# Two layers on one core: the query/key stage reordered into a pipeline by groups, and an orthogonalisation with shorter first and last rounds

**Profile.** The page is one execution under the profiler, slowest core; times in us unless marked ns, Lnnn a source line. Parts: engine busy times, 40 slices in busy tenths (PEclk is TensorE's granted clock), DMA queues, the critical chain, the costliest instruction groups (busy, mean ns, idle before and its releaser), DMA issues.

```text
span 1445.6 us, 16560 instructions
## 1 busy us (share of the span) xinstructions
PE 1162.2 (80%) x4825; PEld 691.3 (48%) x4825; DVE 943.4 (65%) x2037; ACT 447.0 (31%) x844; POOL 507.3 (35%) x461
## 2 busy tenths in 40 slices
PE   3899999914756744899999889999988997399990
PEld 2444444402435522455555645555565665277770
DVE  5788888775679798576677466776744665323324
ACT  3544544235333322121221322121233232233340
POOL 4778888932235247200000000000000466245551
PEclk9899999966978775899999999999999998599995
DMA  4311222000000004100019000000000112434415
GB/s 136 109 57 57 73 68 77 7 0 1 1 0 0 1 7 165 40 22 15 22 51 382 15 8 22 15 22 16 6 15 7 47 50 70 124 88 126 111 46 184
DMA packets 60188, 81.82 MB, mean 57 GB/s; under 512 B 8620, under 2 KB 34622, under 8 KB 59617
## 3 DMA queue, kind: packets, MB, share of 16 engines
q1 hardware_dynamic: 55201, 72.54, 16.0%
q0 software_dynamic: 4672, 8.55, 1.9%
q10 hardware_dynamic: 256, 0.03, 0.0%
HBM read 33.77 MB, written 31.99 MB: 45 GB/s over the span
## 4 chain that ended last, share of the span: by engine, by line
PE 64%; DVE 18%; issue 7%; POOL 4%; ACT 4%; DMA 2%; SPq 1%; DVEq 0%; POOLq 0%; ACTq 0%
PE banks L1516 45%; PE banks L1405 7%; PE banks L1551 2%; PE banks L1337 2%; PE banks L1338 2%; PE banks L1493 1%; DVE arena L1990 1%; DVE X L1878 1%; PE banks L1346 1%; DVE arena L682 1%; POOL arena L936 1%; DVE arena L1798 1%; DVE q_small L649 1%; ACT XN L1158 1%; POOL arena L943 1%
## 5 line engine op out<-in xcount | busy, mean ns | idle before, releaser
L1516 PE MATMUL banks<-arena 128*128 128x128 f32 (+4 forms) x1516 | 392.2, 397 | 7.6 <-DVE arena L2084 4.5
L1516 PEld LDWEIGHTS banks<-arena 128*128 128x128 f32 (+1 forms) x1516 | 209.4, 191 | 89.3 <-issue 61.5
L1405 PE MATMUL banks<-arena,ident 128*128 128x512 f32 x368 | 172.7, 601 | 10.8 <-DVE arena L1829 9.8
L1022 POOL IOTA arena<- 128x32 f32 x1 | 0.2, 204 | 508.5 <-DVE ttt_val_w L2091 508.5
L2029 DVE TENSOR_TENSOR arena<-banks,arena 128x512 f32<-128x512 f32 x64 | 44.3, 692 | 133.2 <-ACT arena L1228 133.2
L936 POOL TENSOR_TENSOR arena<-arena 128x512 f32<-128x512 f32 x96 | 112.2, 1194 | 14.8 <-ACT arena L1095 14.8
L1054 POOL DMA_INDIRECT expert_out_scratch<-arena x80 | 80.5, 1006 | 97.0 <-DVE arena L2286 76.0
L1405 PEld LDWEIGHTS banks<-arena,ident 128*128 128x128 f32 x368 | 67.1, 192 | 87.5 <-issue 64.4
L1829 DVE TENSOR_TENSOR arena<-arena,banks 128x512 f32<-128x512 f32 x152 | 96.2, 676 | 0.5 <-PE banks L1405 0.5
L1231 ACT ACTIVATE arena<-banks 128x512 f32<-128x512 f32 x64 | 38.2, 597 | 145.4 <-PE banks L1551 145.4
L943 POOL TENSOR_TENSOR arena<-arena 128x512 f32<-128x512 f32 x64 | 81.3, 1271 | 5.0
(11 more groups left out here) (316 smaller groups left out, 2145.3 us busy)
## 6 DMA issues: line engine op xcount, KB each, us to landing
arena<-arena SPq DMA_DIRECT2D x64, 224.0 KB
arena<-expert_in_scratch SPq DMA_DIRECT2D x16, 580.5 KB
expert_in_scratch<-arena SPq DMA_DIRECT2D x4, 1225.5 KB
expert_in_scratch<-arena SPq DMA_DIRECT2D x5, 967.5 KB
arena<-kT_scratch SPq DMA_DIRECT2D x16, 256.0 KB, 2.7
arena<-k_scratch SPq DMA_DIRECT2D x16, 256.0 KB, 2.7
arena<-in_L_ffn_W_dram SPq DMA_DIRECT2D x16, 256.0 KB, 3.1
arena<-expert_out_scratch SPq DMA_DIRECT2D x8, 512.0 KB, 7.1
```

The lines of the kernel that those rows point to most:

```text
L1405: m = nc.tensor.matmul(bank[ACC[b % 2]][:], ident[:], src, start=first, stop=last)
L1516: return nc.tensor.matmul(out_, lhsT, rhs, start=start, stop=stop)
```

**Starting point.**

- time of three runs: 1448.94, 1450.80, 1450.99 us; median 1450.80
- profiled execution: 1447.38 us, of which the traced span is 1445.6
- busy in the span: PE 1162.2 (80%), DVE 943.4 (65%), POOL 507.3 (35%), ACT 447.0 (31%)
- mean granted clock of PE: 0.912 of full speed

**Reference program.**

```python
def _newton_schulz(G, iters=5):
    a, b, c = (3.4445, -4.775, 2.0315)
    X = G / (jnp.linalg.norm(G) + 1e-07)
    ...
    for _ in range(iters):
        A = X @ X.T
        X = a * X + (b * A + c * (A @ A)) @ X
    ...
qkv = x @ qkv_w + qkv_b
q, k, v = jnp.split(qkv, 3, axis=-1)
...
q = q / (jnp.linalg.norm(q, axis=-1, keepdims=True) + 1e-06) * qn_scale + qn_bias
k = k / (jnp.linalg.norm(k, axis=-1, keepdims=True) + 1e-06) * kn_scale + kn_bias
...
def loss_fn(p):
    h = jax.nn.swish(k_ttt @ p['gate']) * (k_ttt @ p['val'])
    pred = h @ p['proj']
    return jnp.mean((pred - v_ttt) ** 2)
for _ in range(TTT_STEPS):
    grads = jax.grad(loss_fn)(theta)
    theta = {kk: _muon_update(theta[kk], grads[kk]) for kk in theta}
h_q = jax.nn.swish(q_ttt @ theta['gate']) * (q_ttt @ theta['val'])
o = h_q @ theta['proj'] @ proj_w + proj_b
```

**Patch.** The query/key stage becomes one loop over groups on every engine, written out in full. In round i, PE projects group i, transposes the scaled queries and keys of group i-3, and turns the keys of group i-4 back into rows; DVE adds the bias for group i and takes norms and scales of group i-2; ACT normalises group i+1, copies transposes, takes the roots of group i-1, squares group i, copies out the turned keys and queries of group i-3 and the turned-back keys of group i-4. Scale and bias of queries and keys are applied by ACT in the copies after the transposes, where they are one number for each partition; four copies on DVE, four transposes on PE and one more copy prepare these numbers (`affine`). POOL keeps the sums of squares only. Keys as rows come from a second transpose (`turn_k_back`). The transposes have one bank each (0, 1, 6, 7) in place of two. SP stores turned keys and queries of group g and row keys of group g-1, and issues the loads of the first two groups of keys before it stores the last group's row keys. POOL's bias add waits for all stores.

In the orthogonalisation DVE copies the gradients and their transposes out, PE's sum for the norm goes behind the transposes, the rounds are written out, the first round takes M = B without a product, and the last one makes no AB and no next A. PE waits for `Wp_` only at the first product that reads it.

```diff
# SP
+            def save(dram, staged, ready, saved, g):
+                sp.wait_ge(ready.sem, ready.at(g + 1))
+                sp.dma_start(dram[g:g + 1]..., staged[:, g % 2, :]).then_inc(saved[g % 2].sem, saved[g % 2].unit)
...
+                    for g in range(NB + 1):
+                        if g < NB:
+                            save(kT_dram, kTs, kT_ready, kT_saved, g)
+                            save(qT_dram, qTs, qT_ready, qT_saved, g)
+                        if g:
+                            save(k_dram, kBs, kB_ready, k_saved, g - 1)
+                        if g == NB - 1:
+                            sp.wait_ge(kqT_mm.sem, kqT_mm.at(4))
+                            saved_k(0)
+                            saved_k(1)
+                    for g in range(2, NB):
+                        saved_k(g)
# POOL
-            by_pairs(pool, NB, q_affine)
+            for s in range(2):
+                pool.wait_ge(k_saved[s].sem, k_saved[s].at(NB // 2))
+                pool.wait_ge(kT_saved[s].sem, kT_saved[s].at(NB // 2))
+                pool.wait_ge(qT_saved[s].sem, qT_saved[s].at(NB // 2))
...
             with pool.Fori(0, NB) as g:
                 pool.tensor_tensor(out=X[...], in0=X[...], in1=b_proj[...], op=ALU.add)
# ACT
+            def normalised5(g):
...
+                    nc.scalar.activation(xs5[:, g % 2, j * P:(j + 1) * P], X[:, n, :], ACT.Identity,
+                                         bias=shift[:, n:n + 1], scale=rstd[:, n:n + 1])
+            def root(g):
+                act.wait_ge(sum_sq_ready.sem, sum_sq_ready.at(g + 1))
...
+            def turned_kq(g):
...
+                nc.scalar.activation(kTs[:, g % 2, :], bank[6][:], ACT.Identity, bias=affine[:, 1:2], scale=affine[:, 0:1])
...
+            for i in range(NB + 4):
+                if i + 1 < NB:
+                    normalised5(i + 1)
+                    xT5_copy(i + 1)
+                if 1 <= i <= NB:
+                    root(i - 1)
+                if i < NB:
+                    squares(i)
+                if 3 <= i < NB + 3:
+                    turned_kq(i - 3)
+                if 4 <= i:
+                    turned_back(i - 4)
...
-                for m, sg_ in enumerate(("gP", "gG", "gV")):
-                    nc.scalar.activation(GR[:, m, :], bank[5 + m][:], ACT.Copy)
...
-                    nc.scalar.activation(GT[:, m]..., bank[1 + m][:], ACT.Copy)
# PE
+            for i in range(NB + 4):
+                if i < NB:
+                    pe.wait_ge(xT5_ready.sem, xT5_ready.at(i + 1))
+                    for j in range(TPB):
+                        if j == TPB - 1 and i + 1 < NB:
+                            xT5_transposes(i + 1)
...
+                        nc.tensor.matmul(bank[2 + j][:, 0:3 * D], xT5[...], w_qkv[:])
+                if 3 <= i < NB + 3:
+                    turn_kq(i - 3)
+                if 4 <= i:
+                    turn_k_back(i - 4)
...
-                    pe.wait_ge(ns["pT"].sem, ns["pT"].at(r))
...
+                for it in range(NS_ITERS):
...
+                        if it < NS_ITERS - 1:
+                            mm(bank[4 + m][:, P:2 * P], nsA[:, m, :], nsB[:, m, :])
+                        if it:
+                            mm(bank[m][:, 0:P], nsB[:, m, :], nsM[:, m, :])
# DVE
+            for i, v in enumerate((k_scale, k_bias, q_scale, q_bias)):
+                nc.vector.tensor_copy(tiled4[:, i, :]..., v[:].unsqueeze(1).to_broadcast([P, H, HD]))
...
+            for i in range(NB + 2):
+                if i < NB:
+                    bias_qkv(i)
+                if i >= 2:
+                    unit(i - 2)
...
+                    nc.vector.tensor_copy(GR[:, m, :], bank[5 + m][:])
+                for m in range(3):
+                    nc.vector.tensor_copy(GT[:, m]..., bank[1 + m][:])
...
-                for m in range(3):
-                    nc.vector.tensor_copy(nsM[:, m, :], ident[:])
-                with dve.Fori(0, NS_ITERS) as it:
+                for it in range(NS_ITERS):
```

More of the change, by code:

```diff
@@ L1187, in _ @@
             layernorm_root(act, 4)
-            def xT5_copy(g, s):
+            def normalised5(g):
+                if g >= 2:
+                    act.wait_ge(xT5_mm.sem, xT5_mm.at(g - 1))
+                for j in range(TPB):
+                    n = g * TPB + j
+                    nc.scalar.activation(xs5[:, g % 2, j * P:(j + 1) * P], X[:, n, :], ACT.Identity,
+                                         bias=shift[:, n:n + 1], scale=rstd[:, n:n + 1]).then_inc(ln["out"].sem, ln["out"].unit)
@@ L1475, in _ @@
             m.then_inc(wpT_mm.sem, wpT_mm.unit)
+            pe.wait_ge(wide_made.sem, wide_made.at(4))
+            for i in range(4):
+                m = nc.tensor.transpose(bank[4][:, i * P:(i + 1) * P], tiled4[:, i, :], ident[:])
+            m.then_inc(affine_mm.sem, affine_mm.unit)
             pe.wait_ge(x2_ready.sem, x2_ready.at(NB))
             pe.wait_ge(wpT_ready.sem, wpT_ready.at(1))
-            def xT5_transposes(g, s):
+            pe.wait_ge(affine_ready.sem, affine_ready.at(1))
@@ L1485, in xT5_transposes @@
                 m.then_inc(xT5_mm.sem, xT5_mm.unit)
-            def qkv(g, s, last=False):
-                pe.wait_ge(xT5_ready.sem, xT5_ready.at(g + 1))
-                for j in range(TPB):
-                    if j == TPB - 1 and not last:
-                        xT5_transposes(g + 1, 1 - s)
-                    pe.wait_ge(v_biased.sem, v_biased.at((g - 1) * TPB + j + 1))
-                    nc.tensor.matmul(bank[2 + j][:, 0:3 * D], xT5[:, s, j * P:(j + 1) * P], w_qkv[:], start=True, stop=True).then_inc(qkv_mm.sem, qkv_mm.unit)
@@ L1510, in _, with turn_kq @@
-            by_pairs(pe, NB, transposes)
-            pe.wait_ge(kT_ready.sem, kT_ready.at(NB))
+            def turn_kq(g):
+                pe.wait_ge(unit_ready.sem, unit_ready.at(g + 1))
+                for part, (at_, to, done) in enumerate(((D, 6, kT_ready), (0, 7, qT_ready))):
+                    if g:
+                        pe.wait_ge(done.sem, done.at(g))
+                    for j in range(TPB):
+                        m = nc.tensor.transpose(bank[to][:, j * P:(j + 1) * P], QK[:, g * TPB + j, at_:at_ + D], ident[:])
+                    m.then_inc(kqT_mm.sem, kqT_mm.unit)
@@ L1964, in _ @@
[L1964 to L1971 removed]
+                    nc.vector.tensor_tensor(QK[:, n, :], bank[2 + j][:, 0:2 * D], b_qkv[:, 0:2 * D], ALU.add).then_inc(qk_biased.sem, qk_biased.unit)
+                    nc.vector.tensor_tensor(VN[:, n, :], bank[2 + j][:, 2 * D:3 * D], b_qkv[:, 2 * D:3 * D], ALU.add).then_inc(v_biased.sem, v_biased.unit)
@@ L2000, in _ @@
-            iteration = [None]
-            with dve.Fori(0, NB // 2) as i:
-                iteration[0] = i
-                for s in range(2):
-                    unit(2 * i + s, s)
+                dve.wait_ge(nrm_step.sem, nrm_step.at(7 * g + 6))
+                nc.vector.scalar_tensor_tensor(heads, m0, 1.0, r0, ALU.add, ALU.mult).then_inc(nrm_step.sem, nrm_step.unit)
+                dve.wait_ge(nrm_step.sem, nrm_step.at(7 * g + 7))
+                dve.wait_ge(qk_squared.sem, qk_squared.at(g + 1))
```

296 lines of the change are left out of this document (129 added, 167 removed).

**After the run.** Change in run time: -2.2%.

The changed kernel took 1419.22 us (median of four runs, 1415.82 to 1422.4), the kernel before 1449.87 beside it (four runs, 1447.1 to 1450.99). The ratio is 0.9784, with a 95% interval of 0.9768 to 0.98: 30.7 us faster. The forecast was 1422, in a range of 1411 to 1433. The profiled execution took 1417.01 us, of which 1415.0 are span, where the prediction's sum had 1419.8. The mean granted clock is 0.925 in place of 0.912.

What follows compares the result with a forecast made beforehand. It took DVE to bound the new query/key round and PE the gradient steps; -16.1 + 1.5 - 13 = -27.6 us gave 1419.8 from the profiled execution, 1423.2 from the median. Forecast 1422, range 1411 to 1433.

Steps and rivals of the forecast that it cites:

- rival 2: Query/key stage: PE at the low clock becomes the bound, a round of 9.9 us, total 1433 us; chance 0.10.
- ACT's ring: Query/key stage: the chain of work and waits through ACT's queue closes in 7.3 us a round, below DVE's 7.7.
- The round: Query/key stage: one group's round takes 7.7 us on DVE, 6.6 of its own work plus 1.06 from POOL.
- POOL's surcharge: Query/key stage: POOL's sums of squares hold one DVE operation a round, 1.06 us, within nothing to 2.35.
- Rival 1: Query/key stage: all three POOL steps hold DVE, a round of 9.0 us, total 1430 us; chance 0.13.
- The stage: Query/key stage: the first gradient product starts at 566.9 in place of 583.0, so -16.1 us.
- The loads ahead: End of the query/key stage: first key loads would be about 4 us later if they waited for stores to land.
- The bias addition: First two tiles of the gradient step: POOL's additions hold up to four DVE operations, +1.5 us, at most 4.9.
- The orthogonalisation: Both orthogonalisations: earlier first B, shorter last round and fewer branches sum to 13.7 us, taken as -13.
- entries: Orthogonalisation, last gradient's copy to first B: 6.2 us, gaining 3.9 in step 0 and 5.4 in step 1.
- The later wait for `Wp_`: Start of the second gradient step: it brings nothing, as ACT copies `Wp_` first and then loads the sigmoid's table.
- Nothing in the change shortens their tiles: Gradient steps: they are bound by PE and the change does not shorten their tiles.

Runs made afterwards that it cites:

- spread additions: Changed kernel with POOL's eight projection-bias additions spread over eight tiles of the first gradient step, each waiting for a DVE operation: 1420.24 us, ratio 0.9797.
- stage alone: Changed kernel's query/key stage with the orthogonalisation and the wait for `Wp_` of the kernel before: 1428.84 us, ratio 0.9865 to the kernel before.
- the products that kept it up: Changed kernel with three extra unread 512-column products on PE behind the first two products of the second gradient step: 1416.0 us, ratio 0.9771.
- changed kernel's repeat: The changed kernel run once more without any edit, as reference point for the first set of edits: 1419.0 us, ratio 0.9793 to the kernel before.
- the kernel with the wait put back: Changed kernel with PE's wait for the transposed projection weight back at the start of the second gradient step: 1421.09 us, ratio 0.9781.
- three edits: Changed kernel with POOL's sums of squares delayed, its bias additions spread, and three extra unread products in the second gradient step: 1413.35 us, ratio 0.975.

**Why the prediction was right.**

**The bound.** Right. DVE fills the round; ACT's squares still wait for DVE's bias (idle 1.32 us ahead of them), and PE at the low clock did not matter (rival 2) as long as POOL held DVE. The prediction's argument was weaker than it looks: the terms that it lists for ACT's ring add up to 7.8, not 7.3, and would have put ACT ahead of DVE's 7.7. They were priced too high, since without POOL's holds whole rounds took 5.8 to 6.7.

**The round, 7.7 forecast, 7.27 measured.** Two terms were off and partly cancelled, which is luck. The four bias pairs were priced at their mean durations, 2.78; they start 0.53 us apart, so 2.12, because in DVE's queue one operation starts before the recorded end of the one before. The product is 1.23 long and takes 1.15 of the queue in the same way. Norms without POOL: 2.57 against 2.6. POOL's surcharge: 1.45 against 1.06. Rival 1's mechanism, three holds a round, is what happened, at 1.45 and not the 2.35 that it was priced at; the prediction had chosen the one hold that the trace of before showed.

**The stage, -16.1 forecast, -20.35 measured.** Of the 4.2 us that were not forecast, 1.6 are the start: the first projection product came at 491.44 and not at 493.0. They cannot be put down to the change, since in the twelve traces with the same instructions up to there it comes anywhere from 491.20 to 494.26. From there on the stage took 71.22 us where the forecast has 566.9 - 493.0 = 73.9. The tail gave 0.75 of that (7.65 for 8.4), and the stretch from the first projection product to the end of the last norm product 1.9 (63.57 for 65.5). In that stretch the sum had a slip: it gave norms to five rounds and left three groups' norms to the end, where DVE's loop has norms beside the biases in six rounds and leaves two groups. At its own prices the right count is 2 x 4.8 + 6 x 7.7 + 2 x 3.85 = 63.5. That this meets the 63.57 is luck again: the five rounds from product to product took 36.37 and not 38.5, and the stretch up to and with the first product 19.71 and not 17.3. The mechanism held; what was off is the size and the count of these terms.

**The loads ahead.** 3.1 to 3.7 us for about 4: right.

**The bias addition, +1.5 forecast, +1.9 measured.** Right: of four operations that could be held, three were, for 0.94, 0.95 and 0.95 us more. The clock is not the cause, since it came back 4.1 to 4.2 us into the step in both traces. That the holds make the 1.9 is argued from the rows; the spread additions could not show it, as the clock came back later in their run. The stage alone agrees: with the same clock and holds of 0.26, 0.96 and 0.95 us its step was 1.25 longer than before.

**The orthogonalisation, -13 forecast, -15.0 measured** (6.75 and 8.21). Last rounds -1.70 each, as forecast; the four rounds between -0.93 in each step for -0.5; entries -4.12 and -5.56 for -3.9 and -5.4. But the entries of the kernel before ran partly at the low clock, which the prediction read as their own cost. In the stage alone the old entry took 9.12 us at the full clock; if that is the old entry's price in both steps, 1.0 and 2.5 us of the two gains are the clock's, and the copies on DVE bring 3.1 in each. So the entries came out right partly by luck. And of the prediction's two reasons one holds: not that the transposes no longer wait for the squares, but that their copies lie beside ACT's squares and table load.

**The later wait for `Wp_`.** Right: PE's first product came 4.18 us after the update in place of 5.06, and ACT's first sigmoid 6.29 in place of 6.27.

**What failed.** "Nothing in the change shortens their tiles" was the step on the gradient steps: nothing shortened them, but step 1 became 3.4 us longer, of which the clock made 2.8, as the products that kept it up show. That tiles could take another time was named as what would make the total wrong, without a price. The loss took back most of the stage's surplus, so the total looks better than its parts.

**What stays open.** Where the clock falls is not settled. It fell in the same code at different places: with the same instructions up to there, it was 0.50 without a break until 568 us in the changed kernel's repeat, and rose at 554 and fell again at 565 in the kernel with the wait put back. That filling the gaps keeps it up, three traces with such work in step 1 show. That thin work on PE lets it fall is only argued, since the kernel before, with PE busy for 2.59 of the step's first 4.00 us, stayed at 1.00. Which gap decides, and the 0.6 us by which step 1 stays longer than before at the full clock, no run shows. Some 0.4 of the 0.6 lie ahead of the step's first transposes: DVE's second operation there starts 1.16 us after its first (817.23, 818.39) where it was 0.78 before, and no row shows what it waits for.

**What to carry to other kernels.**

Give POOL its work under DVE operations that read PSUM: one wait on DVE's earlier product brought 4.2 us here. Ahead of a stretch that PE bounds, look at the granted clock of its first tiles in before and after; if it falls, try to fill PE's waits with products that nobody reads, up to the first full tile: that brought 1.7 to 2.8 us in step 1, and 5 us where it was done through the tail into step 0; work that ended ahead of the last wait brought nothing. And price a queue of short operations by the distance of their starts, not by their durations.

**What the hardware showed unexpectedly.**

- The granted clock moved the time by several microseconds. With none of DVE's operations held, the first gradient step took 223.44 us where the clock rose from 0.50 to 1.00 (2.4 GHz) after 4 us (the kernel before), 225.99 where it rose after 9 (spread additions) and 227.47 where it rose after 12.6 (three edits). The Trainium skill, page TensorE: Matmul & The Clock Gate, section "What's actually happening", says that the slow clock is the default and that activity releases it; the traces agree in part, with 1.00 where the gaps were filled and 0.50 through the last 12 us of the unfilled tail in the changed kernel, but four other traces have 1.00 for some 10 us of the same tail.
- 29 extra transposes raised the clock in the tail, and it then fell in the step behind it: a net of nothing (ratio 0.9784). 48 of them with three products kept it at 1.00.
- DVE operations held for 0.6 and 0.95 us cost nothing in a step whose first tiles PE ran at 1.2 GHz: 225.97 us with them, 225.99 without.
- The same stage code starts its first projection product anywhere within 3 us (491.20 to 494.26), so a lead at a single point of two traces holds that much of the runs themselves.
